# Graph layer with typed edges: all edge tiles gathered by GpSimd, edge products scaled on ScalarE behind the matmul and summed on VectorE

**Profile.** The page is one execution under the profiler, slowest core; times in us unless marked ns, Lnnn a source line. Parts: engine busy times, 40 slices in busy tenths (PEclk is TensorE's granted clock), DMA queues, the critical chain, the costliest instruction groups (busy, mean ns, idle before and its releaser), DMA issues.

```text
span 622.5 us, 9756 instructions
## 1 busy us (share of the span) xinstructions
PE 435.1 (70%) x3143; PEld 353.9 (57%) x3143; DVE 362.9 (58%) x913; ACT 172.7 (28%) x402; POOL 408.4 (66%) x384
## 2 busy tenths in 40 slices
PE   0269849977686676787677666587586686586687
PEld 0169638856465564566466555466465465465467
DVE  5966778876545545645556545546545555654633
ACT  2922424423303303302312303303303312312300
POOL 8067775666766576766676675666776676675760
PEclk9755559997977977987998897987987987987989
DMA  5542154333313313323323323313423323322310
GB/s 149 149 107 52 42 173 153 118 115 111 122 50 113 114 52 111 120 60 110 115 60 106 114 57 104 120 50 108 123 53 109 119 60 103 117 59 98 120 47 13
DMA packets 32497, 60.35 MB, mean 97 GB/s; under 512 B 7416, under 2 KB 22836, under 8 KB 29236
## 3 DMA queue, kind: packets, MB, share of 16 engines
q1 hardware_dynamic: 19372, 34.83, 16.8%
q0 software_dynamic: 11776, 24.14, 14.1%
q10 hardware_dynamic: 1296, 0.71, 0.5%
HBM read 56.01 MB, written 3.65 MB: 96 GB/s over the span
## 4 chain that ended last, share of the span: by engine, by line
DMA 56%; issue 16%; PE 16%; POOL 7%; DVE 2%; ACT 1%; SPq 1%; POOLq 0%; DVEq 0%; ACTq 0%
DMA G<-h_table,src_t 55%; POOL G L390 7%; PE out_ps L337 6%; PE acc L693 5%; PE misc L276 2%; DMA xs<-in_x_dram 1%; PE out_ps L328 1%; ACT union_a L543 1%; SPq L402 1%; PE misc L337 1%; PE node_ps L317 0%; POOLq L505 0%; DVE bsel L907 0%; PE misc L328 0%; PE out_ps L330 0%
## 5 line engine op out<-in xcount | busy, mean ns | idle before, releaser
L390 POOL DMA_INDIRECT G<-h_table,src_t x368 | 394.9, 1073 | 196.7 <-DMA G<-h_table,src_t 106.9
L693 PE MATMUL acc<-oh,G 128*128 128x384 f16 (+1 forms) x784 | 147.7, 320 | 150.7 <-issue 91.4
L973 DVE TENSOR_TENSOR S<-S,acc 128x384 f32 x196 | 108.2, 552 | 208.6 <-PE acc L693 208.3
L693 PEld LDWEIGHTS acc<-oh,G 128*128 128x128 f16 x784 | 75.1, 105 | 213.5 <-issue 131.8
L337 PE MATMUL out_ps<-w_all,union_a 128*128 128x128 f32 x768 | 121.8, 326 | 0.0
L337 PEld LDWEIGHTS out_ps<-w_all,union_a 128*128 128x128 f32 x768 | 118.1, 242 | 0.8
L964 DVE TENSOR_SCALAR oh<-iota,seg 128x224 f16<-128x224 f16 (+1 forms) x396 | 102.5, 311 | 10.3 <-issue 10.3
L283 ACT ACTIVATE G<-misc 128x256 f16<-128x256 f32 x24 | 9.2, 384 | 318.8 <-PE misc L276 318.8
L276 PE MATMUL misc<-hh,union_c 128*128 128x256 f16 x600 | 78.7, 276 | 0.0
L276 PEld LDWEIGHTS misc<-hh,union_c 128*128 128x128 f16 x600 | 59.2, 99 | 5.9
L296 ACT ACTIVATE dg<-id,wmask 128x128 f16<-128x128 f16 x200 | 60.7, 385 | 0.0
(11 more groups left out here) (97 smaller groups left out, 172.3 us busy)
## 6 DMA issues: line engine op xcount, KB each, us to landing
union_b<-rc_table SPq DMA_DIRECT2D x25, 1024.0 KB, 4.8
G<-h_table,src_t POOLq DMA_INDIRECT x368, 2.6
h_table<-hh SPq DMA_DIRECT2D x5, 320.0 KB, 2.6
src_row<-in_src_dram SPq DMA_DIRECT2D x24, 64.0 KB, 3.0
out_dram<-os SPq DMA_DIRECT2D x24, 64.0 KB
xs<-in_x_dram SPq DMA_DIRECT2D x4, 320.0 KB, 5.1
w_all<-in_L_gnn_W_node_dram SPq DMA_DIRECT2D x1, 512.0 KB
xs<-in_x_dram SPq DMA_DIRECT2D x1, 256.0 KB
```

The lines of the kernel that those rows point to most:

```text
L390: nc.gpsimd.indirect_dma_start(out=G[:, slot, :], out_offset=None, in_=h_table[:, :], in_offset=bass.IndirectOffsetOnAxis(ap=index, axis=0 ...
L693: last = nc.tensor.matmul(window[:, :, 0:w], G[:, 2 * g_slot + a, part * D:(part + 1) * D], oh[:, o, a, 0:R * w].rearrange("p (t n) -> p t ...
L973: nc.vector.tensor_tensor(span, span, acc[bank][:, 0:R * W].rearrange("p (t n) -> p t n", n=W), ALU.add).then_inc(s_add, 1)
```

**Old kernel.**

| what | value |
|---|---|
| time, median of 3 runs | 619.75 us (616.7 to 619.77) |
| profiled execution, its own time | 624.37 us |
| its span | 622.5 us |
| busy: TensorE (PE) | 435.1 us, 70% |
| busy: VectorE (DVE) | 362.9 us, 58% |
| busy: ScalarE (ACT) | 172.7 us, 28% |
| busy: GpSimd (POOL) | 408.4 us, 66% |
| of PE: the fetch by one-hot (misc<-hh,union_c) x600 | 78.7 us |
| of PE: edge part (out_ps<-w_all,union_a) x768 | 121.8 us |
| of DVE: scaling product (union_a<-S,union_b) x25 | 56.1 us |
| load of the broadcast reciprocals x25 | 1024 KB each, 4.8 us to landing |
| mean granted clock of TensorE | 0.848 |

**Task.**

```python
# N = 3125 nodes, D = 128, E = 50000 edges sorted by dst, T = 16 edge types, 8 node types
h   = maximum(layernorm(x), 0)
hW  = einsum('nd,tdf->tnf', h, W_edge) + b_edge[:, None, :]
msg = hW[etypes, src]
seg = dst * T + etypes
counts = segment_sum(ones(E), seg)          # edges per (node, type)
msg = msg / counts[seg][:, None]
agg = segment_sum(msg, dst)
hN  = einsum('nd,tdf->tnf', h, W_node) + b_node[:, None, :]
out = x + relu(hN[ntypes, arange(N)] + agg)
```

**Patch.** All 391 tiles are gathered by GpSimd; the fetch by TensorE and its loads are gone. The counts stay on the chip: TensorE turns them, and VectorE makes `rc`, with nodes on partitions. S is multiplied by W_edge unscaled, four types at a time, into two PSUM banks in turn. ScalarE copies each type's product out with the reciprocal as its per-partition scale, and writes the 17 terms (node part and 16 types) of each output element side by side (a stride of 17 floats between elements of one copy). VectorE sums the 17 by one reduction and then adds x.

```diff
-        def sp_load_rc(sp, b, p):
-            sp.wait_ge(scaled, b + 1)
-            sp.dma_start(rcb[:, p, :, :].rearrange("p t n -> p (t n)"),
-                         rc_table[bass.ds(b, 1)].rearrange("o t n -> o (t n)").to_broadcast([P, R * P])
-                         ).then_inc(rc_in[p], 16)
...
+        Y = union_a[:, :].rearrange("p (q f t) -> p q f t", q=2, t=R + 1)
...
+        def act_scale(act, b, p, rows=P):
+
+            for k in range(PARTS_O):
+                act.wait_ge(part_mm, PARTS_O * (b + 2) + k + 1)
+                if k == 0:
+                    act.wait_ge(summed, b + 1)
+                for j in range(TQ if k else 1):
+                    t = (k - 1) * TQ + j if k else R
+                    last = nc.scalar.activation(Y[0:rows, p, :, t], part_ps[k % 2][0:rows, j * D:(j + 1) * D], ACT.Copy,
+                                                scale=rc[0:rows, bass.ds(b * R + t, 1)] if k else 1.0)
+                last.then_inc(scaled, 1)
...
+        def pe_part_free(pe, b, k):
+
+            pe.wait_ge(scaled, PARTS_O * b + (2, 1, 3, 4, 5)[k])
...
+        def pe_edges(pe, b, r, k, adds, rows=P):
+            if k == 1:
+                pe.wait_ge(s_add, adds)
+            pe_part_free(pe, b, k)
+            for j in range(TQ):
+                t = (k - 1) * TQ + j
+                last = nc.tensor.matmul(part_ps[k % 2][0:rows, j * D:(j + 1) * D], S[:, t, r * P:r * P + rows],
+                                        w_all[:, t, :], start=True, stop=True)
+            last.then_inc(part_mm, 1)
+
+        def dve_sum(dve, b, p, rows=P):
+            dve.wait_ge(scaled, PARTS_O * (b + 1) + 2)
+            dve.wait_ge(fin, b + 2)
+            nc.vector.tensor_reduce(total[0:rows, :], Y[0:rows, p, :, :],
+                                    AX.X, ALU.add).then_inc(summed, 1)
...
                     for a in range(2):
-                        if not is_fetched(pair, a):
-                            n = gathers_upto(pair, a)
-                            wait_landed(pool, n - NEAR)
-                            pool.sem_inc(issuing, 1)
-                            gather(pool, 2 * slot_of(pair) + a, src_t[:, 2 * pair + a:2 * pair + a + 1], landed[n % TURN])
+                        n = 2 * pair + a
+                        wait_landed(pool, n - NEAR)
+                        pool.sem_inc(issuing, 1)
+                        gather(pool, 2 * slot_of(pair) + a, src_t[:, n:n + 1], landed[n % TURN])
...
                         act_node_out(act, b, g % 2)
+                        act_node(act, b + 1, (g + 1) % 2)
                         if not (first and g == 0):
+                            act_scale(act, b - 1, (g - 1) % 2)
                             act_zero(act, b - 1, (g - 1) % 4)
-                        act_node(act, b + 1, (g + 1) % 2)
-                        act_fetch(act, b)
...
                         if v == 0 and before:
                             pe_out_node(pe, 4 * i + g - 1, (g - 1) % 2)
-                        if v == 2 and before:
-                            pe_out_edge(pe, 4 * i + g - 1, (g - 1) % 2, 0)
-                        if v == 3 and before:
-                            pe_out_edge(pe, 4 * i + g - 1, (g - 1) % 2, 1)
-                        if v in (4, 5, 6):
-                            pe_fetch(pe, 4 * i + g, v - 4)
+                        if v in (1, 2, 3, 4) and before:
+                            pe_edges(pe, 4 * i + g - 1, (g - 1) % 4, v, adds_upto(pair - v - 1))
```

More of the change, by code:

```diff
@@ L52, in gnn_layer @@
     H_SCALE = 4096.0
[L53 to L56, removed]
     PADTYPE = 64
@@ L65, in gnn_layer @@
     CN = NB * P + WQ
-    RCW = NB * R * P // P
+    PARTS_O = 5
+    TQ = R // (PARTS_O - 1)
+    assert NB * R <= 512 and TQ * D <= 512
     h_table = nc.dram_tensor("h_table", (NB * P, 2 * D), F16, kind="Internal").ap()
-    cnt_table = nc.dram_tensor("cnt_table", (NB, R, P), F32, kind="Internal").ap()
-    rc_table = nc.dram_tensor("rc_table", (NB, R, P), F32, kind="Internal").ap()
     ctx = ExitStack()
@@ L85, in gnn_layer @@
         hh = sb("hh", [P, NB, 2 * D], F16)
-        union_a = sb("union_a", [P, 2 * R * P], F32)
+        union_a = sb("union_a", [P, 2 * (R + 1) * P], F32)
         hf = union_a[:, 0:NB * D].rearrange("p (b d) -> p b d", d=D)
-        Sn = union_a[:, :].rearrange("p (q t n) -> p q t n", q=2, t=R)
+        Y = union_a[:, :].rearrange("p (q f t) -> p q f t", q=2, t=R + 1)
         union_b = sb("union_b", [P, 2 * R * P], F32)
@@ L93, in gnn_layer @@
         cnt_q = [union_b[0:R, 0:CN], union_a[0:R, 0:CN]]
-        cnt = cnt_q[0]
-        rc_w = union_a[:, CN:CN + RCW]
-        rcb = union_b[:, :].rearrange("p (q t n) -> p q t n", q=2, t=R)
+        rc = sb("rc", [P, NB * R], F32)
+        total = sb("total", [P, D], F32)
+        grc = sb("grc", [P, R], F32)
+        gcnt = sb("gcnt", [R, P], F32)
         stats = sb("stats", [P, NB, 6], F32)
@@ L139, in gnn_layer @@
             "p (n c) -> p n c", n=WQ)
[L141 to L147, removed]
         dg = sb("dg", [P, 2, K, P], F16)
@@ L156, in gnn_layer @@
         goh = G[:, 8:8 + R * P // (2 * D), :].rearrange("p s d -> p (s d)")
-        grc = sb("grc", [R, P], F32)
         gn = sb("gn", [P, P], F16)
@@ L167, in gnn_layer @@
         node_ps = ps("node_ps", [P, K, P])
-        out_ps = ps("out_ps", [P, P])
+        out_ps = ps("out_ps", [P, 512])
+        part_ps = (out_ps, misc)
         xpad_set = sem("xpad_set")
@@ L186, in gnn_layer @@
         cnt_ready = sem("cnt_ready")
-        cnt_moved = sem("cnt_moved")
+        cnt_turned = sem("cnt_turned")
         ind_ready = sem("ind_ready")
@@ L207, in gnn_layer @@
         rc_ready = sem("rc_ready")
-        rc_stored = sem("rc_stored")
         issuing = sem("issuing")
@@ L213, in gnn_layer @@
         s_add = sem("s_add")
-        rc_in = [sem("rc_in0"), sem("rc_in1")]
+        part_mm = sem("part_mm")
         scaled = sem("scaled")
+        summed = sem("summed")
         zeroed = sem("zeroed")
@@ L220, in gnn_layer @@
         hn_ready = sem("hn_ready")
-        out_mm = sem("out_mm")
         fin = sem("fin")
         os_free = sem("os_free")
-        row_in = [sem("row_in0"), sem("row_in1")]
-        row_used = sem("row_used")
         count_set = sem("count_set")
-        fetch_oh = sem("fetch_oh")
-        fetch_mm = sem("fetch_mm")
-        fetched = sem("fetched")
         stored = [sem("stored0"), sem("stored1")]
@@ L238, in gnn_layer @@
         g_rc = sem("g_rc")
-        g_rcst = sem("g_rcst")
+        g_cnt = sem("g_cnt")
+        g_turned = sem("g_turned")
         FLAG_MAX = 1 << 20
-        def sp_load_rc(sp, b, p):
-            sp.wait_ge(scaled, b + 1)
-            sp.dma_start(rcb[:, p, :, :].rearrange("p t n -> p (t n)"),
-                         rc_table[bass.ds(b, 1)].rearrange("o t n -> o (t n)").to_broadcast([P, R * P])
-                         ).then_inc(rc_in[p], 16)
[L252 to L284, removed]
         def sp_store(sp, b, p, use, rows=P):
@@ L301, in act_node_out @@
             act.wait_ge(node_mm, b + 3)
-            act.wait_ge(out_mm, b + 1)
+            act.wait_ge(part_mm, PARTS_O * b + 1)
             nc.scalar.activation(bs[0:40, p, :], bsel[0:40, bass.ds(b * P, P)], ACT.Copy)
@@ L305, in act_node_out @@
                                  scale=1.0 / H_SCALE).then_inc(hn_ready, 1)
+        def act_scale(act, b, p, rows=P):
[8 more added lines that the diff above has]
+                last.then_inc(scaled, 1)
         def act_zero(act, b, r):
-            act.wait_ge(scaled, b + 3)
+            act.wait_ge(part_mm, PARTS_O * (b + 3))
             nc.scalar.activation(S[:, :, r * P:(r + 1) * P], zeros3, ACT.Copy).then_inc(zeroed, 1)
@@ L320, in pe_node, with pe_out_node @@
             last.then_inc(node_mm, 1)
-        def pe_out_node(pe, b, p, into=None, rows=P):
-            into = out_ps if into is None else into
+        def pe_part_free(pe, b, k):
+            pe.wait_ge(scaled, PARTS_O * b + (2, 1, 3, 4, 5)[k])
+        def pe_out_node(pe, b, p, rows=P):
             pe.wait_ge(hn_ready, b + 2)
-            if into is out_ps:
-                pe.wait_ge(fin, b + 2)
+            pe_part_free(pe, b, 0)
             for k in range(K):
-                nc.tensor.matmul(into[0:rows, 0:D], hN[:, p, k, 0:rows], w_all[:, R + k, :],
+                nc.tensor.matmul(out_ps[0:rows, 0:D], hN[:, p, k, 0:rows], w_all[:, R + k, :],
@@ L329, in pe_out_node @@
                                  start=(k == 0), stop=False)
[L330 to L354, removed]
@@ L356, in dve_finish @@
-        def dve_finish(dve, b, p, result=None, rows=P):
-            result = out_ps if result is None else result
-            dve.wait_ge(out_mm, b + 3)
+            nc.tensor.matmul(out_ps[0:rows, 0:D], bs[0:40, p, 0:rows], bias[0:40, :],
+                             start=False, stop=True).then_inc(part_mm, 1)
+        def pe_edges(pe, b, r, k, adds, rows=P):
[7 more added lines that the diff above has]
```

(107 more changed lines are left out.)

**Forecast.** GpSimd's gathers bound the kernel: 90.9 + 350 x 1.25 = 528 us, plus 12 us of stalls, 17.5 us behind the last gather and 6 us more gives 564 us; a risk from the sum moves it to 568 us, range 553 to 593.

**After the run.** Change in run time: -8.4%.

The changed kernel takes 567.32 us, the median of 10 runs (565.58 to 570.26), against 619.87 us (614.95 to 623.12) for the kernel before on the same chip: a ratio of 0.9159 with a 95% interval of 0.9128 to 0.919. The forecast was 568 us.

A forecast was written before the change was run, and what follows sets the result against it.

The forecast's parts named there:

- The sum: Whole kernel: last gather at 528 us, plus 12 us of stalls, 17.5 us behind it and 6 us more, giving 564 us.
- a risk that did not come true: VectorE's new sum might hold up gathers as the product did, 1.1 us per block, 26 us in all; moves 564 to 568.
- GpSimd as the limit: Steady part: GpSimd gathers bound the kernel, 1.25 us from one start to the next, 0.945 us median duration.
- The load as a source of stalls: Block end: after the 1 MB load of broadcast reciprocals is issued, a later gather waits 2.32 us for an earlier landing.
- The product as a source of stalls: Block end: VectorE's 2.29 us scaling product lies over a gather, which takes 2.05 us in place of 0.94.
- What stays of the stalls: Gather row of the changed kernel: 12 us of stalls stay, half a microsecond per block.
- The fetch as free to remove: TensorE's fetch: removal takes 78.7 us off an engine that is not the limit and adds 23 gathers behind 90.9 us.
- ScalarE and the tail: ScalarE: 17 copies take 6.5 us of a 20 us block with room; the last two blocks add 6 us at the end.
- The bound of 385 ns: ScalarE's small copies: at most 385 ns each, by the row of a 128x128 copy.
- TensorE's lower clock: Blocks: less work drops TensorE's clock, its work grows towards 605 us, blocks take 23.5 us or more; 645 us in all.
- Two premises: TensorE: 356 us of work remain after the fetch goes, and the clock rose whenever TensorE was kept busy.

**Why the prediction was right.**

The kernel took 567.3 us where 568 us had been forecast. The main cause is that GpSimd's row of gathers, one per 1.25 us, sets the time, and that the change takes away the two things that held it up most: a 1 MB load per block, worth 49 us when it was put back into the changed kernel, and a float32 product of two SBUF operands per block, worth about 31 us when put back (35 us, of which a fill with zeros ahead of the blocks cost 3.8). From 90 us on the stalls in that row fell from 105 us to 13 us.

That the number came within 1 us is in part luck. The sum gave 564 us for the end of the work, and that end was measured at 565.6 us: the last gather starts 0.9 us later than reckoned, and 0.8 us more lie behind it. To this the forecast added 4 us for a risk that did not come true, while the time measured from outside is 1.8 us longer than the span from first to last work (567.42 against 565.6 us in the profiled execution), which the sum had left out.

**GpSimd as the limit.** Confirmed. In the changed kernel gathers start every 1.25 us with 12.6 us of stalls in 451 us. With only the fetch by TensorE taken out of the kernel before, TensorE and VectorE had less to do and the time rose, from 621.24 to 639.38 us, since some 24 more gathers were in the row.

**The load as a source of stalls.** Confirmed. The kernel before without its repeated 1 MB load took 578.81 us (before: 621.24 us), and the changed kernel with such a load put back took 616.69 us (without: 567.32 us). The load lengthens no gather itself (at most 1.18 us with it); it delays landings (the longest 6.2 us against 3.6), and a gather waits for the third before it, so that waits for a landing grew from 66.0 to 122.7 us. The Trainium skill, page DMA: Bandwidth & Descriptors, section Issuing engines are not separate DMA queues, says that transfers of all issuing engines run on the same 16 DMA engines and interleave; this pair of runs fits that, as the load was issued by SyncE and the delayed landings were those of GpSimd's gathers.

**The product as a source of stalls.** Confirmed. With a float32 product of the same size put back on VectorE, on data that nothing else uses, the changed kernel took 602.57 us, of which 3.8 us are one fill with zeros ahead of the blocks. A gather under it took 2.25 us in place of 0.94. The price per block was 1.4 us (33 us of stalls in 24 blocks), where the prediction had read 1.1 us from a single gather.

**What stays of the stalls.** 12 us were allowed, half a microsecond per block, and 12.6 us were measured. No row stood behind the 12 us, so this is a hit by luck, and the stalls are not spread by blocks either: 6.3 us of them are what three waits of 2.34 to 2.45 us have over the usual 0.30 us (before the gathers at 185.3, 321.8 and 457.9 us), for which the profile names no releaser. The chance that the new sum would hold gathers up as the product had, which moved the forecast from 564 to 568 us, did not come true. A gather under the 2.41 us sum takes 0.94 us, and one more reduction of 2.27 us per block, put where the product had been, left the kernel at 571.21 us, of which 3.8 us are a fill ahead of the blocks.
**The fetch as free to remove.** Nearly. The prediction took the fetch for work of an engine that is not the limit. In fact it also held gathers up: without it the kernel before had 94 us of stalls and not 105, so its removal cost 18 us and not 30. The trace shows how for about 4 of the 11 us: the fetch's comparison on VectorE has two SBUF operands too, and a gather that starts within one takes 1.19 us. The other 7 us or so lie in waits for which the profile names no releaser; their cause is open. The sum for the changed kernel did not depend on this, as it counted only the stalls that would stay.

**ScalarE and the tail.** ScalarE's new copies stay off the path until the tail. The bound of 385 ns for one of them was too low, as the page gives a mean of 474 ns; but they overlap, and four pass in 1.26 us. So the 17 copies of a block take about 5.4 us (4 x 1.26 and one of 0.39) where 6.5 us had been reckoned. The last two blocks cost 6.8 us behind the last gather where 6 us had been allowed. **TensorE's lower clock**, the feared way to a slower kernel, did not come: its mean granted clock is 0.847 of full in the changed kernel and 0.848 before. Two premises about it were off. TensorE is busy for 388.9 us and not for the 356 us that subtracting the fetch's 78.7 us had left. Groups on the page overlap (TensorE's matmul groups shown for the kernel before add up to 460 us of 435.1 us busy), so one group's time is not what its removal frees; what else the new kernel adds was not separated. And the clock does not rise whenever TensorE is kept busy: from 46 to 68 us of the kernel before, TensorE had an instruction under way all the time and the granted clock stood at 0.50. Even the kernel with a granted clock of 0.73 in its blocks, the one without the fetch, had fewer stalls in its gathers than the kernel before.

**What does not add up exactly.** The parts measured one by one (load 53 us and product 33 us put back into the changed kernel, fetch 11 us taken from the kernel before) make 97 us, while the whole change removed 93 us. Taken from the kernel before, the load was worth 44 us and not 53. A profiled execution lies up to 4.5 us from the median of its kernel, so differences of 4 us say little; beyond that, stalls of one kind may hide behind another's, and how much was not separated. A second reading of the two traces gives the same picture. From 90 us on, the time that gathers last beyond 0.945 us each fell from 40 to 2 us (328 gathers in 350.3 us, 352 in 334.1 us), and the waits for a landing beyond 0.30 us each fell from 53 to 6 us (159 waits in 100.8 us, 201 in 66.0 us). The 12.6 us that are left were not traced to a cause.

**What to carry to other kernels.**

Where an engine issues a long row of small transfers at a fixed pace, count its stalls as the time between first and last start less the pace times the count, and then look in one period for what lies over each long or late one. An engine far from being the limit can still hold the row up, by the kind of its operation (here a product of two SBUF operands against a reduction of one) and not by its busy time; and a large transfer, issued by an idle engine for a later block, delays the landing of the small ones that the row waits for. Moving a per-column factor behind the matmul, where it is a per-partition scale, can remove both a broadcast load and a product at the price of a longer tail.

**What the runs showed of the hardware that was not expected.**

The end of a gather that VectorE holds back is very regular. In the kernel before, all 22 gathers that start at least 0.05 us into the float32 product end 0.81 to 0.83 us after the product does, whether they last 1.68 or 3.04 us. A gather that is under way before the product starts is not held: the one begun at 280.38 us, against 280.39 us for the product, takes 0.94 us. With the load of the reciprocals left out, a gather ends 0.82 us after the end of a 0.67 us float16 comparison (402.16 against 401.34 us), and in the changed kernel with a product put back most end 0.80 to 0.83 us after it (408.20 against 407.40 us), three of 22 about 1.02 us after.

A fill of 128x4096 float32 in SBUF on VectorE, with no SBUF input at all, also held a gather, and one that had started 0.36 us ahead of it. It stands in the timeline of the changed kernel with one more reduction per block, ahead of the blocks:

```profile
96.11 4.71 POOL L338 DMA_INDIRECT G<-h_table,src_t  x1 [0.30 <-issue]
...
96.47 3.47 DVE L930 MEMSET union_b<- 128x4096 f32 x1 [0.80 <-issue]
```

The gather ends at 100.82 us, 0.88 us after the fill. Nor does an operation with one SBUF input always leave gathers alone: in the changed kernel a gather of 5.37 us lies under a product of two SBUF operands and a following minimum with one:

```profile
72.95 3.47 DVE L922 TENSOR_TENSOR bsel<-union_b,union_a 16x3200 f32<-16x3200 f32 x1
76.46 1.81 DVE L925 TENSOR_SCALAR bsel<-bsel 16x3200 f32<-16x3200 f32 x1
```

```profile
73.03 5.37 POOL L336 DMA_INDIRECT G<-h_table,src_t  x1 [0.30 <-issue]
```

It ends at 78.40 us, not 0.82 us after the product's end at 76.42 us but 0.13 us after the end of the minimum. So two SBUF operands are not the only thing that holds a gather back; which of the other operations with one operand or none do so was not tried.
